# Sixteen graphs written out one after another, and the first layer's experts gated on VectorE instead of TensorE

## The chip, the cores and the metric

The kernel runs on one core of a Trainium2 chip. The metric is the device time of one execution in microseconds (us); for the kernel before it is the median of three runs. Where a time inside an execution is given, it counts from the start of the profiled span.

## What is computed

A batch of 16 graphs of 512 nodes with 256 features goes through two layers, each of them a graph attention followed by a mixture of experts. Only these lines of the reference matter here (layer 0's experts, and the frame around them):

```
x = x + _L0_gnn_ref(_layernorm(x), adj, ...)      # attention over 512 nodes, then elu
x = x + _L0_ffn_ref(_layernorm(x), ...)
x = x + _L1_gnn_ref(_layernorm(x), adj, ...)      # attention, only the 16 largest kept per row
x = x + _L1_ffn_ref(_layernorm(x), ...)           # 8 experts, rows sorted by expert

# _L0_ffn_ref
logits = x @ router_w + router_b
topw, topi = jax.lax.top_k(logits, 2); topw = softmax(topw)
mask = zeros((t, 4)).at[arange(t)[:, None], topi].set(topw)
h = jax.nn.silu(jnp.einsum('td,edh->teh', xf, expert_w) + expert_b)   # all 4 experts, 256 wide
comb = jnp.einsum('te,teh->th', mask, h)
out = comb @ out_w + out_b
y = xf + out
return norm_w * (y / sqrt(mean(y * y) + EPS))
```

So layer 0 computes all four experts for every node and sums them with gates that are zero for two of the four; layer 1 sends each row to its two experts only.

## The kernel before

The execution has two stages. In the first (up to about 1300 us) the graphs are worked through; each is held as four row tiles `t` of 128 nodes, or as two halves `h` of two tiles. It ends by scattering every row to the lists of its two layer-1 experts in memory. In the second stage (from about 1328 us) a loop goes over tiles of 256 sorted rows of one layer-1 expert each. The change touches the first stage only.

Two sets of buffers (`u` = 0 or 1, the number of the graph modulo 2) hold two graphs at a time, so that the later half of one graph's work stands between pieces of the earlier half of the next graph's. What each engine does in which order is written out by hand in the table `CYCLE`: one list of step names for each of TensorE ("tensor"), VectorE ("vector"), ScalarE ("scalar") and GpSimd ("gpsimd"), where the bars divide stretches that belong in turn to the one graph and to the other. `run_graphs` emits a list for each engine: the first graph's opening steps, one round, then a hardware loop (`Fori`) of seven turns with two rounds in each, and the closing steps. Engines meet only through semaphores; each executes its own list strictly in order. In the loop the values waited for are computed from the turn number in registers. The helper `hold` waits for a semaphore and then issues a semaphore increment of its own, which keeps the instructions behind it back.

The steps that the change and the prediction touch, in a graph's order:

- `stats` on VectorE and then GpSimd give the normalisation; `xn0` to `xn3` on TensorE (L708) transpose 128x128 blocks, `xt` on ScalarE (L562) copies them out of the accumulation banks.
- `sd`, `row`, `s`: the attention's scores (L730, L738, L748, L749). `sd0`/`sd1` on VectorE (L1028 to L1040) makes the row parts, which `row` on TensorE turns, ScalarE copies (L602), and `s` adds. `max` on VectorE (L1047) finds the row maxima; `kth` and `keep` select the 16 largest and mask; `exp` on ScalarE; `p` and `attn` on TensorE (L763, L773) transpose the weights and multiply; `elu` on VectorE closes the attention.
- `logits0`, `top0`: layer 0's router; VectorE makes the gates `gate0`.
- `z` on TensorE (L790, L793): the four experts of one row tile, 512 columns in each of two banks; on ScalarE `tanh(z/2)` (L633) into a staging buffer; on VectorE `z`: (tanh + 1) times the bank (L1112), which is SiLU up to a factor of two that sits in the gates.
- `diag` on ScalarE (L598): the identity matrix scaled by each gate, four 128x128 blocks per row tile. `cb` on TensorE (L807): expert outputs times these diagonal blocks, summed over the four experts, which gates, sums and transposes in one.
- `comb` copies the result out, `out` (L816, L818) multiplies by the output weights, `y` adds and squares, `x2` on GpSimd and VectorE (L1117 to L1126) normalises.
- `wh`, `row1`, `s1` and so on: layer 1's attention; `logits1`, `top1`, `choice`, `slots`: its router and the places of the rows; `xn3` makes the rows, `send` on GpSimd scatters them (L527), `split` on GpSimd splits layer-1 weights into two halves of precision; `store` writes x.

The two lines that say how the old SiLU is shared, and the loop of `run_graphs`:

```
eng.activation(staging(("z", t, g)), b[:, :], ACT.Tanh, scale=0.5 / SZ).then_inc(s_tanh[u], 1)
eng.scalar_tensor_tensor(z[:, :], z[:, :], 1.0, bank_of(u, ("z", t, g))[:, :], ALU.add, ALU.mult).then_inc(s_hid[u], 1)

with eng.Fori(0, TURNS - 1) as i:
    both(0, i + 1, i)
    both(1, i + 1, i + 1)
```

## Time and profile before

| what | value |
|---|---|
| median of three runs | 1986.94 us (1986.61 to 1987.15) |
| profiled execution, its own time | 1991.7 us |
| its span from the first to the last instruction | 1989.8 us, so 1.9 us lie around it |
| mean granted TensorE clock | 0.921 of full speed |
| busy share of the span | TensorE 88%, VectorE 68%, ScalarE 58%, GpSimd 31% |
| first stage, from the first `link` to the last `choice` | 34.2 to about 1296 us |
| second stage | about 1328 to 1989.8 us |

The shares are means over two stages with different limits. What the change is worth is to be read from the first stage alone, and there from one round of the pipeline, the time from one graph's start to the next's. Two things are read beside the busy times: the clock that TensorE was granted in a stretch (1.00 is 2.4 GHz, 0.50 is 1.2 GHz), and what an engine's idle time before an instruction ended with; "issue" stands where the trace shows nothing that it waited for.

### The profile page before, as it was taken

The numbers are of one execution on the slowest core, as the hardware profiler recorded it, in microseconds if no ns is written. First come the engines' busy times: TensorE is split into PE (matmuls) and PEld (weight loads), VectorE is DVE, ScalarE is ACT, GpSimd is POOL, SyncE is SP. The second block draws the span as 40 slices with busy tenths as digits, with TensorE's granted clock in tenths as the row PEclk, the third lists the DMA queues.
The fourth block names the chain that finished last, engine by engine and source line by source line (L and its number), as shares of the span: only waits on it lengthen the run. The fifth ranks groups of instructions, "written<-read, shape, count | busy, mean of one in ns | idle before, by whom it ended". The sixth has DMA issues, their size and how long they took to land.

```text
span 1989.8 us, 43321 instructions
## 1 busy us (share of the span) xinstructions
PE 1742.1 (88%) x11692; PEld 1290.0 (65%) x11693; DVE 1343.4 (68%) x4140; ACT 1153.4 (58%) x2666; POOL 614.3 (31%) x645
## 2 busy tenths in 40 slices
PE   3889988988988988997897898529999999999998
PEld 2556566556655655665564575428888888888886
DVE  2487775875876876876876877536666666666665
ACT  1456555655555655565565575316666666666665
POOL 1124223233243243152251241133333333333333
PEclk9889888888889898898898898759999999999999
DMA  4012112022021020120121110033333434343333
GB/s 135 11 43 76 38 50 77 22 65 76 8 81 48 30 86 35 43 86 32 46 76 35 54 44 12 3 118 62 57 61 57 63 54 64 54 64 59 59 59 59
DMA packets 85220, 109.56 MB, mean 55 GB/s; under 512 B 9024, under 2 KB 70336, under 8 KB 85062
## 3 DMA queue, kind: packets, MB, share of 16 engines
q0 software_dynamic: 27136, 36.81, 11.1%
...
## 4 chain that ended last, share of the span: by engine, by line
PE 73%; DVE 11%; issue 8%; ACT 3%; DMA 2%; POOL 1%; SPq 1%; DVEq 0%; POOLq 0%; ACTq 0%
PE bank L870 17%; PE bank L773 12%; PE bank L888 10%; PE bank L793 6%; PE bank L807 6%; PE bank L818 3%; PE bank L755 3%; PE bank L763 3%; PE bank L708 2%; DVE top L1047 2%; PE bank L847 2%; DVE xn L1051 2%; PE bank L885 1%; PE bank L748 1%; PE bank L730 1%
## 5 line engine op out<-in xcount | busy, mean ns | idle before, releaser
L870 PE MATMUL bank<-xt,f1h 128*128 128x256 f16 x2304 | 383.3, 273 | 1.6 <-DVE xt L1217 1.6
L545 POOL DMA_INDIRECT out<-whx,tsel x144 | 224.7, 1560 | 448.2 <-ACT whx L673 351.9
L870 PE MATMUL bank<-xt,f1l 128*128 128x256 f16 x1152 | 315.0, 273 | 0.0
L773 PE MATMUL bank<-whx,S 128*128 128x256 f32 x1024 | 242.3, 384 | 3.5 <-ACT S L614 1.5
L870 PEld LDWEIGHTS bank<-xt,f1h 128*128 x2304 | 226.1, 98 | 28.8 <-issue 2.0
L1230 DVE SCALAR_TENSOR_TENSOR S<-S 128x256 f32<-128x256 f32 x288 | 122.5, 425 | 171.7 <-ACT S L657 167.0
L888 PE MATMUL bank<-f2h,xn 128*128 x1152 | 213.7, 274 | 0.0
L773 PEld LDWEIGHTS bank<-whx,S 128*128 128x128 f32 x1024 | 188.2, 191 | 33.4 <-ACT S L614 8.7
L793 PE MATMUL bank<-ewh,S 128*128 128x512 f16 x512 | 196.0, 426 | 0.0
L506 POOL TENSOR_SCALAR nmean<-mv 128x4 f32<-128x4 f32 x32 | 6.2, 195 | 596.5 <-DVE mv L1015 596.5
L656 ACT ACTIVATE S<-bank,bsel 128x256 f32<-128x256 f32 x288 | 136.5, 474 | 88.6 <-PE bank L870 81.2
L609 ACT ACTIVATE stage<-bank,b 128x512 f32<-128x512 f32 x128 | 88.5, 692 | 159.1 <-DVE S L1074 89.4
L888 PE MATMUL bank<-f2l,xn 128*128 x576 | 157.0, 273 | 0.0
L1232 DVE SCALAR_TENSOR_TENSOR S<-bank,bsel,S 128x256 f32<-128x256 f32 x288 | 139.3, 484 | 10.2
L527 POOL DMA_INDIRECT rows<-pay,slot x128 | 125.3, 979 | 46.7 <-issue 46.7
L657 ACT ACTIVATE S<-bank,bsel 128x256 f32<-128x256 f32 x288 | 134.7, 468 | 0.0
L888 PEld LDWEIGHTS bank<-f2h,xn 128*128 128x128 f16 x1152 | 112.5, 98 | 28.8
L562 ACT ACTIVATE xt<-bank 128x512 f32<-128x512 f32 x128 | 73.8, 597 | 89.8 <-PE bank L708 83.9
L673 ACT ACTIVATE whx<-bank,gsel 128x256 f32<-128x256 f32 x144 | 60.5, 471 | 112.6 <-PE bank L888 111.1
L870 PEld LDWEIGHTS bank<-xt,f1l 128*128 x1152 | 113.1, 98 | 13.4
L793 PEld LDWEIGHTS bank<-ewh,S 128*128 128x128 f16 x512 | 53.8, 105 | 93.2 <-issue 57.1
L1047 DVE MAX8 top<-bank 128x8 f32<-128x512 f32 x128 | 84.1, 692 | 39.6 <-PE bank L749 37.6
...
## 6 DMA issues: line engine op xcount, KB each, us to landing
...
out<-whx,tsel POOLq DMA_INDIRECT x144, 3.8
...
rows<-pay,slot POOLq DMA_INDIRECT x128
```

The lines of the kernel that those rows point to most:

```text
L527: eng.indirect_dma_start(rows, bass.IndirectOffsetOnAxis(slot[:, u, k, t:t + 1], 0), pay[u][:, t, :], None).then_inc(s_scat[u], 16)
L545: eng.indirect_dma_start(out, bass.IndirectOffsetOnAxis(tsel[:, q, s:s + 1], 0), ys[q][:, s, :], None, compute_op=ALU.add).then_inc(s_add, 16)
L656: eng.activation(th[c], pmm[c][:, 0:SLOTS], ACT.Tanh, scale=0.5 / SZ, bias=bsel[:, v, c:c + 1]).then_inc(s_th, 1)
L657: eng.activation(z1[c], pmm[c][:, 0:SLOTS], ACT.Identity, scale=0.5 / SZ * SX / SZ, bias=bsel[:, v, HC + c:HC + c + 1]).then_inc(s_th, 1)
L773: ins = eng.matmul(o[:, 0:D], PT[u][:, t, m, :], val[:, m, :], start=(m == 0), stop=(m == T - 1))
L793: ins = eng.matmul(o[:, :], xh[u][:, s, c, t * P:(t + 1) * P], w[:, c, g * BANK:(g + 1) * BANK], start=False, stop=(c == KC - 1 and s == 1))
L807: ins = eng.matmul(o[:, c * 2 * P + (t % 2) * P:c * 2 * P + (t % 2 + 1) * P], hid[:, f:f + P], DG[u][:, t % 2, e, :], start=(e == 0), stop ...
L870: ins = eng.matmul(pmm[c][:, half * SLOTS:(half + 1) * SLOTS], w[:, bass.ds(e, 1), k, f:f + P].rearrange("p e f -> p (e f)"), gxh[v][:, s, ...
L888: ins = eng.matmul(o, x[q][:, c, s * P:(s + 1) * P], w[:, bass.ds(e, 1), c, :].rearrange("p e f -> p (e f)"), start=False, stop=(c == HC - ...
L1047: did(eng.max(top[:, u, t, :], bank_of(u, ("s", l, t))[:, :]))
L1230: eng.scalar_tensor_tensor(th[c], th[c], 1.0, z1[c], ALU.add, ALU.mult).then_inc(s_silu, 1)
L1232: eng.scalar_tensor_tensor(av[c], pmm[c][:, SLOTS:2 * SLOTS], bsel[:, v, 2 * HC + c:2 * HC + c + 1], th[c], ALU.add, ALU.mult).then_inc(s_ ...
```

## The change

1. The loop is gone. `CYCLE` is now one list per engine with a lag ahead of the names: 0 for the newer graph, 1 for the one before. `run_graphs` goes through 17 rounds in Python, so that all steps of all graphs are written out, with constants for semaphore values and addresses. With constants, `hold` only waits. SyncE's loads of graphs are written out as well.
2. The experts of layer 0: ScalarE computes SiLU in one pass, without VectorE's part. `diag`, `cb` and VectorE's `z` are removed. A new VectorE step `g` multiplies a row tile's four expert outputs by their gates and sums them (one TENSOR_SCALAR, three SCALAR_TENSOR_TENSOR of 128x256), and `comb` on TensorE transposes the sum.
3. The steps stand in another order on every engine, the experts' `z` close together at the end of a round, and a few banks are numbered anew.

```diff
-def runs(first, text):
-
-    return [((first + k) % 2, name) for k, run in enumerate(text.split("|")) for name in run.split()]
+def order(text):
...
 CYCLE = {
-    "tensor": runs(0, """
-        xn0h0 xn0h1 | cb1 z3 | sd0 | cb2 | row0 s0t0 s0t1 s0t2 s0t3 | cb3 outh0 | p0t0 p0t1 | outh1 | attn0t0 p0t2 attn0t1 |
-        xn2h0 | p0t3 attn0t2 attn0t3 | xn2h1 wh0 wh1 wh2 wh3 | xn1h0 | row1 s1t0 s1t1 s1t2 s1t3 | xn1h1 logits0 z0 | p1t0 p1t1
-        attn1t0 p1t2 attn1t1 p1t3 attn1t2 attn1t3 | z1 | xn3h0 xn3h1 | cb0 | logits1 | z2 | choice"""),
...
+    "tensor": order("""
+        0: xn0h0 xn0h1 1: outh1 0: sd0 1: xn2h0 xn2h1 wh0 0: row0 1: wh1 0: s0t0 s0t1 1: wh2 0: s0t2 s0t3 1: wh3 row1 s1t0
+        s1t1 s1t2 0: p0t0 1: s1t3 0: p0t1 attn0t0 p0t2 attn0t1 p0t3 attn0t2 attn0t3 1: p1t0 p1t1 attn1t0 p1t2 attn1t1 p1t3
+        attn1t2 0: xn1h0 xn1h1 1: attn1t3 0: logits0 1: xn3h0 0: z0 z1 z2 1: xn3h1 0: combh0 z3 1: logits1 0: combh1 outh0 1:
+        choice"""),
+    "vector": order("""
+        0: stats0 1: yh1 x2h0 x2h1 0: sd0 1: stats2 0: max0h0 max0h1 1: sd1 0: keep0t0 keep0t1 1: max1h0 0: keep0t2 keep0t3 1:
+        kth0 max1h1 kth1 keep1t0 keep1t1 0: elu0h0 1: keep1t2 0: stats1h0 1: keep1t3 0: elu0h1 stats1h1 xn1h0 xn1h1 xl1h0
+        xl1h1 1: elu1h0 0: logits0 1: elu1h1 0: top0 g0 g1 g2 1: stats3 0: g3 1: logits1 0: yh0 1: top1 slots"""),
+    "scalar": order("""
...
+        pt1t2 attn1t1 pt1t3 0: xh1h0 xh1h1 1: attn1t2 attn1t3 0: top0 z0 z1 z2 1: xt3h0 xt3h1 0: z3 combh0 1: xn3 top1 0:
+        combh1 yh0 1: store"""),
...
             eng.wait_ge(s, v)
-            eng.sem_inc(s_held, 1)
...
+            if not isinstance(v, int):
+                eng.sem_inc(s_held, 1)
+
+        def run_graphs(name_of_engine, step):
+
+
+            for n in range(B + U - 1):
+                for lag, name in CYCLE[name_of_engine]:
+                    if 0 <= n - lag < B:
+                        step(name, (n - lag) % U, (n - lag) // U)
...
-            with eng.Fori(0, TURNS) as i:
+            for i in range(TURNS):
...
-                    for e in range(E0):
-                        ins = eng.activation(DG[u][:, t % 2, e, :], ident[:, :], ACT.Copy, scale=gate0[:, u, t, e:e + 1])
-                    ins.then_inc(s_diag[u], 1)
...
-                        eng.activation(staging(("z", t, g)), b[:, :], ACT.Tanh, scale=0.5 / SZ).then_inc(s_tanh[u], 1)
+                        eng.activation(staging(("z", t, g)), b[:, :], ACT.Silu, scale=1.0 / SZ).then_inc(s_hid[u], 1)
...
-                    for c in range(KC):
-                        for e in range(E0):
-                            hid = stage_of(u, ("z", t, e // 2))
-                            f = (e % 2) * D + c * P
-                            ins = eng.matmul(o[:, c * 2 * P + (t % 2) * P:c * 2 * P + (t % 2 + 1) * P], hid[:, f:f + P],
-                                             DG[u][:, t % 2, e, :], start=(e == 0), stop=(e == E0 - 1))
-                    ins.then_inc(s_cbd[u], 1)
+                elif name.startswith("comb"):
+                    h = int(name[-1])
+                    eng.wait_ge(s_used[u], at(i, 2 * T, USED_FIRST + (2 * h + 2) * 2))
+                    turn_rows(("comb", h), h, comb[u])
...
+                elif name[0] == "g":
+
                     t = int(name[1:])
...
+                        if ex == 0:
+                            ins = eng.tensor_scalar(o, hid, gt, 0.0, ALU.mult, ALU.add)
+                        else:
+                            ins = eng.scalar_tensor_tensor(o, hid, gt, o, ALU.mult, ALU.add)
```

How the instructions now stand is shown at three places; the line numbers behind the change are those of the changed file.

TensorE, before: inside the loop, the second half of a row tile's experts (`z3`, L790 and L793), the next graph's `sd0` (L730) and the diagonal products of the third row tile (L807).

```order
L790 MATMUL bank<-brow,ones 128x512
L793 MATMUL bank<-ewh,S 128x512
L793 MATMUL bank<-ewl,S 128x512
L793 MATMUL bank<-ewh,S 128x512 x2
L793 MATMUL bank<-ewl,S 128x512
L793 MATMUL bank<-ewh,S 128x512
L714 REGISTER_ALU
L730 MATMUL bank<-urw,xt 128x2 x8
L798 REGISTER_ALU
L799 REGISTER_ALU
L320 REGISTER_ALU
L807 MATMUL bank<-S,stage 128x128 x8
```

TensorE now, at the end of a round: the last experts of `z3` (L771), `logits1` (L794), `combh1` (L686, transposes of the gated sum in whx), `outh0` (L784, L786), and the first of `choice` (L803).

```order
L771 MATMUL bank<-ewl,S 128x512
L771 MATMUL bank<-ewh,S 128x512
L794 MATMUL bank<-urw,xt 128x8 x8
L686 MATMUL bank<-ident,whx 128x128 x4
L784 MATMUL bank<-brow,unscale 128x256
L786 MATMUL bank<-ow,xt 128x256 x2
L784 MATMUL bank<-brow,unscale 128x256
L786 MATMUL bank<-ow,xt 128x256 x2
L803 MATMUL bank<-chose,before 128x8
```

The eight products with the diagonals (L807) of each row tile are gone, and four transposes stand there for each half; the register instructions between matmuls are gone too.

ScalarE before, in the round ahead of the loop: `top0` (L628), `attn` and `pt` of the other graph (L619, L620, L614), `diag0` (L598) and `z0` (L633).

```order
L628 ACTIVATE e<-dif 128x4
L619 ACTIVATE S<-bank,rinv 128x256
L620 ACTIVATE S<-bank,rinv 128x256
L614 ACTIVATE S<-bank 128x512
L598 ACTIVATE S<-ident,gate 128x128 x4
L633 ACTIVATE stage<-bank 128x512 x2
```

ScalarE now, from `top0` (L606) of one graph over its `z0` to `z3` (L611) to `top1` of the other (again L606):

```order
L606 ACTIVATE e<-dif 128x4
L611 ACT_TABLE_LOAD
L611 ACTIVATE stage<-bank 128x512 x2
L611 ACTIVATE xin<-bank 128x512 x2
L611 ACTIVATE stage<-bank 128x512 x2
L549 ACTIVATE xt<-bank 128x2x256 x2
L611 ACTIVATE xin<-bank 128x512 x2
L549 ACTIVATE xt<-bank 128x2x256
L576 ACTIVATE pay<-xr,shift,rstd 128x256 x4
L606 ACT_TABLE_LOAD
L606 ACTIVATE e<-dif 128x4
```

The scaled diagonals are gone. A load of the activation table stands ahead of the first SiLU and another ahead of the next exponential; the program has 33 such loads where it had one.

VectorE before, in the same round: the end of `top0` (L1002, L1004), `elu1h0` (L1085, L1090, L967) and `z0` (L1112), and `elu1h1` behind it.

```order
L1002 TENSOR_TENSOR g<-oh,w 128x64
L1004 TENSOR_TENSOR gate<-g 128x32
L1085 SCALAR_TENSOR_TENSOR S<-S 128x2x256
L1090 SCALAR_TENSOR_TENSOR xr<-S,xr 128x512
L967 BN_STATS stats<-xr 128x6 x2
L1112 SCALAR_TENSOR_TENSOR stage<-stage,bank 128x512 x2
L1085 SCALAR_TENSOR_TENSOR S<-S 128x2x256
```

VectorE now, from the end of `top0` (L970, L972) through `g0` to `g3` (L1089, L1091), with the close of `stats3` (L983) ahead of `g3`, to the start of `logits1` (L1115):

```order
L970 TENSOR_TENSOR g<-oh,w 128x64
L972 TENSOR_TENSOR gate<-g 128x32
L1089 TENSOR_SCALAR whx<-stage,gate 128x256
L1091 SCALAR_TENSOR_TENSOR whx<-stage,gate,whx 128x256 x3
L1089 TENSOR_SCALAR whx<-xin,gate 128x256
L1091 SCALAR_TENSOR_TENSOR whx<-xin,gate,whx 128x256 x3
L1089 TENSOR_SCALAR whx<-stage,gate 128x256
L1091 SCALAR_TENSOR_TENSOR whx<-stage,gate,whx 128x256 x3
L983 BN_AGGR mv<-stats 128x2 x4
L1089 TENSOR_SCALAR whx<-xin,gate 128x256
L1091 SCALAR_TENSOR_TENSOR whx<-xin,gate,whx 128x256 x3
L1115 TENSOR_TENSOR lg<-bank,rstd 128x32
```

For each row tile, two instructions over 512 columns became four over 256, each of the last three reading what the one before it wrote.

## Rows read from the trace of the kernel before

**Rows 1.** Stretches of the first stage: start:end and length, then busy us by engine.

```profile
34.20:81.80 47.60, 32.05 (x143) 19.65 (x144) 21.06 (x69) 21.51 (x44) 10.20 (x10) 0.89 0.15 46
...
466.30:621.90 155.60, 135.12 (x756) 92.41 (x756) 112.66 (x364) 89.76 (x198) 48.22 (x61) 0.89 0.16 53
621.90:773.80 151.90, 133.30 (x756) 90.70 (x756) 112.00 (x364) 89.54 (x198) 48.39 (x61) 0.91 0.16 54
1159.60:1296.00 136.40, 106.52 (x589) 74.99 (x585) 89.42 (x295) 69.38 (x155) 31.14 (x44) 0.86 0.08 26
```

**Rows 2.** The loop's branch on TensorE's sequencer: ns min/median/max, first and last start.

```profile
L353 PEldq COMPARE_BRANCH  x7: 83/4688/4924, 308.8 to 1230.4; - x7
```

**Rows 3.** TensorE in order of time (start us, us) where the loop turns.

```profile
467.74 0.90 PE L708 MATMUL bank<-ident,xin 128*128 128x128 f32 x3 [4.34 <-issue]
470.53 1.33 PE L708 MATMUL bank<-ident,xin 128*128 128x128 f32 x5 [1.89 <-issue]
```

**Rows 4.** TensorE in order of time at full clock, from experts to `cb`.

```profile
533.25 0.38 PE L790 MATMUL bank<-brow,ones 3*128 3x512 bf16 x1
...
536.59 1.04 PE L708 MATMUL bank<-ident,xr 128*128 128x128 f32 x8
537.46 1.95 PE L807 MATMUL bank<-S,stage 128*128 128x128 f32 x16
```

**Rows 5.** A stretch in which the granted clock was at its lower level, columns as in the first group.

```profile
584.90:595.10 10.20, 7.63 (x41) 2.76 (x40) 9.21 (x26) 2.93 (x5) 0.00 (x0) 0.50 0.17 54
```

**Rows 6.** TensorE in order of time, just ahead of this stretch.

```profile
579.78 0.65 PE L708 MATMUL bank<-ident,xn 128*128 128x128 f32 x4 [0.35 <-DVE xn L1021]
582.59 0.38 PE L738 MATMUL bank<-identb,dpart 128*3 128x128 bf16 x4 [2.16 <-DVE dpart L1040]
583.73 0.39 PE L748 MATMUL bank<-link,identb 128*128 128x512 bf16 x1 [0.75 <-ACT drow L602]
```

**Rows 7.** VectorE in order of time, parts of one round.

```profile
651.12 0.88 DVE L1124 SCALAR_TENSOR_TENSOR whx<-whx,rr,nw 128x256 f32<-128x256 f32 x2
652.04 0.69 DVE L1126 TENSOR_TENSOR xr<-xr,whx 128x512 f32<-128x512 f32 x1
...
661.59 0.71 DVE L1021 TENSOR_SCALAR xn<-xr,mv,rstd 128x256 f32<-128x256 f32 x2
...
663.24 0.17 DVE L1040 TENSOR_TENSOR dpart<-drest,dpart 128x4 bf16<-128x4 f32 x1
...
665.53 1.33 DVE L1047 MAX8 top<-bank 128x8 f32<-128x512 f32 x2 [0.86 <-PE bank L749]
667.01 0.09 DVE L1051 MATCH_VALUE_LOAD xn<-top,bank 128x8 f32 x1
...
681.63 0.18 DVE L1101 SCALAR_TENSOR_TENSOR lg<-bank,rb 128x16 f32<-128x16 f32 x1
...
684.57 0.68 DVE L1085 SCALAR_TENSOR_TENSOR S<-S 128x512 f32<-128x512 f32 x1
...
686.68 1.27 DVE L1112 SCALAR_TENSOR_TENSOR stage<-stage,bank 128x512 f32<-128x512 f32 x2
```

**Rows 8.** Groups by line and shape: xcount, busy us, mean ns, idle us before them.

```profile
L527 POOL DMA_INDIRECT rows<-pay,slot x128 | 125.3, 979 | 46.7 <-issue 46.7
...
L598 ACT ACTIVATE S<-ident,gate 128x128 f32<-128x128 f32 x256 | 80.6, 399 | 4.9 <-PE bank L807 3.2 <-DVE gate L1004 1.2
...
L1021 DVE TENSOR_SCALAR xn<-xr,mv,rstd 128x256 f32<-128x256 f32 x64 | 35.8, 601 | 0.6 <-POOL rstd L484 0.6
...
L496 POOL TENSOR_TENSOR f1l<-wst,f1h 128x1024 f32 x14 | 30.0, 2142 | 2.4 <-POOL f1h L494 2.4
...
L568 ACT ACT_TABLE_LOAD x1 | 1.3, 1283 | 0.7 <-PEq L1287 0.7
```

**Rows 9.** VectorE in order of time while GpSimd split weights.

```profile
582.38 2.53 DVE L1021 TENSOR_SCALAR xn<-xr,mv,rstd 128x256 f32<-128x256 f32 x2
```

**Rows 10.** VectorE in order of time, the last graph's second `y`.

```profile
1246.90 0.69 DVE L1117 TENSOR_TENSOR whx<-bank,xn 128x512 f32<-128x512 f32 x1 [1.85 <-PE bank L818]
```

More of the change, by code:

```diff
@@ L44 @@
 SLOPE = 0.2
-def runs(first, text):
-    return [((first + k) % 2, name) for k, run in enumerate(text.split("|")) for name in run.split()]
-CYCLE = {
-    "tensor": runs(0, """
-        xn0h0 xn0h1 | cb1 z3 | sd0 | cb2 | row0 s0t0 s0t1 s0t2 s0t3 | cb3 outh0 | p0t0 p0t1 | outh1 | attn0t0 p0t2 attn0t1 |
-        xn2h0 | p0t3 attn0t2 attn0t3 | xn2h1 wh0 wh1 wh2 wh3 | xn1h0 | row1 s1t0 s1t1 s1t2 s1t3 | xn1h1 logits0 z0 | p1t0 p1t1
-        attn1t0 p1t2 attn1t1 p1t3 attn1t2 attn1t3 | z1 | xn3h0 xn3h1 | cb0 | logits1 | z2 | choice"""),
-    "vector": runs(0, """
-        stats0 | z2 | sd0 | z3 | max0h0 max0h1 keep0t0 keep0t1 | yh0 | keep0t2 | yh1 | keep0t3 | x2h0 x2h1 stats2 | elu0h0
-        stats1h0 elu0h1 stats1h1 xn1h0 | sd1 | xn1h1 xl1h0 | max1h0 kth0 | xl1h1 | max1h1 kth1 keep1t0 keep1t1 keep1t2 keep1t3
-        | logits0 top0 | elu1h0 | z0 | elu1h1 stats3 | z1 | logits1 top1 slots"""),
-    "scalar": runs(0, """
-        link xt0h0 xt0h1 | z2 diag2 diag3 z3 combh0 | xn0 row0 exp0t0 exp0t1 | combh1 | exp0t2 exp0t3 pt0t0 | yh0 yh1 | pt0t1
-        attn0t0 pt0t2 | xt2h0 | attn0t1 pt0t3 attn0t2 attn0t3 | xt2h1 wh0 wh1 wh2 wh3 | xh1h0 | row1 | xh1h1 | exp1t0 exp1t1
-        exp1t2 pt1t0 exp1t3 pt1t1 attn1t0 pt1t2 | top0 | attn1t1 pt1t3 | diag0 z0 | attn1t2 attn1t3 xt3h0 xt3h1 | diag1 z1 |
-        xn3 top1 store"""),
-    "gpsimd": runs(1, """
-        split1 | stats0 send split0 | x2h0 x2h1 stats2 | stats1h0 stats1h1 | split2 stats3"""),
@@ new lines, in order @@
+def order(text):
+    steps, lag = [], 0
+    for word in text.split():
+        if word.endswith(":"):
+            lag = int(word[:-1])
+        else:
+            steps.append((lag, word))
+    return steps
+CYCLE = {
+    "tensor": order("""
[8 more added lines that the diff above has]
+    "scalar": order("""
+        0: link xt0h0 xt0h1 1: yh1 xt2h0 0: xn0 row0 1: xt2h1 wh0 wh1 wh2 0: exp0t0 1: wh3 0: exp0t1 1: row1 0: exp0t2 exp0t3
+        pt0t0 pt0t1 attn0t0 pt0t2 attn0t1 1: exp1t0 exp1t1 0: pt0t3 1: exp1t2 pt1t0 exp1t3 0: attn0t2 attn0t3 1: pt1t1 attn1t0
+        pt1t2 attn1t1 pt1t3 0: xh1h0 xh1h1 1: attn1t2 attn1t3 0: top0 z0 z1 z2 1: xt3h0 xt3h1 0: z3 combh0 1: xn3 top1 0:
+        combh1 yh0 1: store"""),
+    "gpsimd": order("""
+        1: x2h0 x2h1 0: stats0 1: stats2 split2 0: send split0 stats1h0 stats1h1 1: stats3 0: split1"""),
@@ L83 @@
 NB_RING, NST = 4, 2
-BANK_AT = {k: n for n, k in enumerate(k for k, b in BANKS if k[0] != "cb")}
+BANK_AT = {k: n for n, (k, b) in enumerate(BANKS)}
 BANK_NO = dict(BANKS)
```

93 lines of the change are left out of this document (33 added, 60 removed).

## The prediction

> **What bounds the kernel now.** I read the table of stretches first. It gives 307.5 us for four graphs in the loop, 76.9 us for a round; in each round TensorE is busy 67.1 us, VectorE 56.2, ScalarE 44.8 [rows 1]. So TensorE leads. The second stage and the 34 us between the stages have the same instructions in both kernels and are left out of the sum.
>
> Two things make TensorE's 67.1 us longer than its work. The granted clock averages 0.90 [rows 1], and since it has only the levels 0.50 and 1.00 it was at the lower one (1.2 GHz) for a fifth of the time, 15.4 us a round. TensorE is busy some 75% of such a stretch [rows 5], so half of that, 5.8 us, is the price, and the work at 2.4 GHz is 61.3 us. The fall comes behind thin stretches: just ahead of the one shown TensorE had waited 0.35, 2.16 and 0.75 us within 4 us [rows 6]. Second, at the loop's turn TensorE stands still with nothing that the trace shows to wait for: 4.34 and 1.89 us [rows 3], its branch taking 4.7 us in six of seven executions [rows 2], the seventh falling out of the loop. That is 6.2 us for two rounds, 3.1 a round. The straight code ahead of the loop has no such wait.
>
> The Trainium skill ("Runtime: NRT & Kernel Launch", Instruction fetch mechanics) says that code is fetched ahead in order, that a taken branch outside the fetched part waits for a fetch, and that full unrolling avoids this. By that rule the whole of this stall goes, and the trace agrees with a 4.7 us branch.
>
> **The change, part by part, in us of one round.**
>
> TensorE: four `cb` of 1.95 us (pipelined, 7.6 together) go, and eight transposes at 0.87 come [rows 4]: 61.3 - 7.6 + 0.9 = 54.6. TensorE stops being the fullest engine.
>
> ScalarE: the diagonals go (80.6 us over 16 graphs, 5.0), two table loads of 1.28 come [rows 8]: 44.8 - 5.0 + 2.6 = 42.4. SiLU over 512 columns I take as long as tanh.
>
> VectorE: four `z` of two instructions go (1.27 a pair [rows 7], 5.0 in all). A `g` is a TENSOR_SCALAR and three SCALAR_TENSOR_TENSOR of 256 columns. No row shows exactly these. The nearest are a TENSOR_SCALAR with two scalars, 0.71 for two (0.36 each) when undisturbed, and L1124 with one scalar, 0.88 for two; an instruction that waits for its predecessor starts 0.04 later [rows 7]. That is 0.36 + 3 x 0.47 = 1.8 a tile, 7.1 for four; net +2.1. Bounds: below, 0.40 for each of the three, 6.2 in all, net +1.2; above, 0.60 for the first, the mean of the same TENSOR_SCALAR over all its executions [rows 8], and 0.50 for the others, 8.4 in all, net +3.4. That mean is high because of GpSimd: while it split weights, a pair took 2.53 instead of 0.71 [rows 9]. I take the undisturbed value, since the splits lie under two or three instructions only.
>
> VectorE's gaps: by the start times some 50 instructions a round start 0.04 behind the one they need, and 17 start 0.15 behind a `hold` (665.53 + 1.33 against 667.01) [rows 7]: 4.6, an estimate. With constants `hold` issues no increment; I take the 0.15 down to 0.05, bounds 0.04 and 0.15, so 2.9 remain (2.7 to 4.6). VectorE's own time is then 56.2 + 2.1 + 2.9 = 61.2, more than TensorE's 54.6: VectorE becomes the pacer.
>
> Its waits, from walking through one round of the new order:
> - `sd0` and `sd1` each send a small result through TensorE (`row`), ScalarE and TensorE (`s`) before `max` can begin. From the end of the last part (663.24 + 0.17) to MAX8 at 665.53 that takes 2.1 now [rows 7]. Behind `sd0` now stands only `stats2` (0.4): wait 1.8, and 0.2 for the next tiles. Behind `sd1` stand `keep0t0 keep0t1` (two passes over 512 columns and a reciprocal, 1.45): wait 0.65.
> - `xn1h1` comes right behind `stats1h1` and waits 0.6 for GpSimd; `xl1h1` waits 0.65 for TensorE and ScalarE.
> - Experts: call the start of `elu1h0` S. VectorE works to S + 7.2 (an `elu` 2.1, `logits0` with `top0` 2.9 [rows 7]). TensorE starts `z0` at S + 2.0 and needs 3.4 a tile (533.25 to 536.59) [rows 4], and SiLU follows within 0.7. `g0` and `g1` find their inputs; the two halves of `z2` come at S + 11.2 and 12.9, those of `z3`, behind two transposes, at 15.5 and 17.2. At 1.8 a tile and with `stats3` ahead of `g3` VectorE waits 0.4, 0.8, 1.3 and 0.8: 3.3.
> - `logits1` and `yh0`, behind TensorE's `logits1`, `combh1` and `outh0`: 1.1.
>
> Sum of waits 8.3; 61.2 + 8.3 = 69.5.
>
> Clock: the walk leaves TensorE with half of 29 to 38 us empty (it waits for `keep1`), as thin as the stretch ahead of the fall in [rows 6]. At 1.2 GHz behind it, `attn1` to `logits0` reach `z0` 2.9 later; a second such place lies around `xn2` at the start of a round, 0.8. Together 3.7: 73.2. But these delays and the walk's waits aren't all additive: VectorE's 56.2 hold some 2.7 of blocks by GpSimd (three splits in two rounds at the 1.8 of [rows 9]), and a block ahead of a wait shortens the wait. I take 1.9 off: **a round of 71.3 us**.
>
> What the reordering moves past queues: `send` (eight DMA issues of 0.98 with gaps of 0.3, 10.2 us [rows 8]) now stands on GpSimd behind `split2` and ahead of `split0` (three passes, the longest 2.1 [rows 8], some 4.2) and `stats1`. Started at about 11, all of it ends near 30, and `stats1h0` is wanted at 37: covered by 7. SyncE's load of x waits for the last `g` of the graph two before, a whole round ahead of its use; the adjacency matrix for the next graph waits for `link`, as now. The table load ahead of `z0` lies while TensorE fills the first bank; the one ahead of `top1` ends as its gap is ready: both cost nothing, and 1.3 each if that cover is gone.
>
> Ends: now the first stage lasts 1296 - 34.2 = 1261.8. In the new one the first graph alone takes 60 (47.6 now [rows 1], plus `z2 z3` and the end of layer 0); then come 15 rounds; the last graph alone needs 53 (from the `y` at 1246.90 [rows 10] to 1296, plus the transposes and `outh1` ahead of it), less 2 for `link`'s place: 111 + 15 x 71.3 = 1180.5, which is 81.3 less than now. The profiled execution's 1991.7 becomes 1910.4; the median lies 4.8 below that execution: **1906 us**. Break-even is a round of 76.7.
>
> **The rivals.**
> A. *Only the work goes.* Waits and clock stay as they are and the removed work comes off in full: 76.9 - 3.1 - 6.7 = 67.1 a round, 1843 us. For it: TensorE leads today. Against: VectorE's 61.2 leaves only 5.9 for all waits, where the walk finds 8.3.
> B. *The table loads and `g` lie in the open.* Both loads exposed (2.6), and `g` at its upper bound (1.3): 75.2 a round, 1964 us. For it: `top1` waits behind `xn3` in ScalarE's queue, and behind it stands `combh1`, for which the next `outh1` waits. Against: the gap that it needs comes no sooner. The Trainium skill ("ScalarE: Activation LUTs", What ACT_TABLE_LOAD costs) adds 1.38 us of drain to the 1.28 of each switch and advises to group functions by table set, which speaks against this change; the trace agrees on 1.28 and shows no switch with its drain. By that figure, an estimate, both loads in the open would be 5.3 a round.
> C. *Slower: the clock feeds on the idle time.* TensorE is busy 54.6 of 71.3 (77%) instead of 67.1 of 76.9 (87%). If the thin places run together, the lower clock holds over 30 us of a round instead of 15.4, experts included. At 75% busy that costs 11 instead of 3.7, a round of 78.6, 2015 us. It decides from 5.4 us beyond my clock term. Against: most waits of TensorE in the walk are under 1.7 us, and the thirteen microseconds of experts run without a pause.
>
> **How the numbers follow.** My forecast, rounds of 69.5 to 73.5: 0.52. A or near it (below 69.5): 0.18. B or near it (73.5 to 76.4): 0.17. C: 0.10. Within 0.2% (4 us, about what a measurement of this kernel can tell from no change): 0.03. Faster: 0.52 + 0.18 + 0.17 = 0.87. The range runs from 1850 (a round of 67.6: the walk without clock loss, blocks hidden in waits) to 1970 (75.6: B, with 0.4 of the `hold` gaps kept); it leaves out a few per cent of A and all of C.
>
> **What would show it right or wrong.** No branch or long "issue" wait on TensorE before 1150 us; 16 rounds between 67 and 76 us; VectorE busy 57 to 60 of each and above TensorE's share of work; L1091 at 0.43 to 0.48 us; MAX8 waiting for `s` by 2 us in each round; table loads of 1.28 that nobody waits for; the clock at 0.5 for 10 to 20 us of a round. The prediction is wrong if TensorE still leads (then A), if ScalarE's `top1` or the first SiLU is what others wait for (B), or if the mean clock falls under 0.8 (C).

## The result, and the profile after

The changed kernel takes 1914.62 us (median of 3 runs, 1912.93 to 1916.59) against 1986.94: a ratio of 0.9637 (95% interval 0.9615 to 0.9659), 72.3 us less. The forecast was 1906, its range 1850 to 1970. The profiled execution took 1912.93 us, its span 1911.1.

ScalarE runs `link` once for each graph, so its starts mark the rounds. The row for its line in the changed kernel:

```profile
L555 ACT ACTIVATE link<-adj x16: 1892/1894/1912, 32.3 to 1097.8; 128x2048 bf16<-128x2048 int32 x16
```

The second starts at 95.1, so a round is (1097.8 - 95.1) / 14 = 71.6 us. The first stage divides into the time to the second `link` (first graph), 14 rounds, and the rest from the sixteenth `link` to the last `choice` on TensorE. For both kernels and the experiments below, in us from such starts (the last column is how much of a round the granted clock stood at 1.2 GHz; after_again is the changed kernel once more, so two profiles of one kernel can differ by 0.4 us a round):

```
                        first   round    last   stage   lower clock
before                   47.6   76.98   135.2   1260.6   15.8
after                    62.8   71.62   119.1   1184.6   15.8
after_again              62.0   72.06   119.7   1190.4   16.6
unroll_only              49.1   73.92   135.0   1219.1   14.1
unroll_no_hold           47.3   74.32   134.8   1222.7   12.2
hold_increments          61.3   72.53   119.9   1196.6   17.3
old_order                48.1   76.26   135.2   1250.8   26.1
old_order_tanh           49.0   73.42   131.4   1208.2   24.4
tanh_no_switch           60.5   71.80   119.0   1184.9   16.3
new_order_old_experts    65.6   78.47   124.7   1288.9   17.3
fill_thin_places         64.5   70.81   115.4   1171.2    4.9
fill_z_early             64.5   69.77   116.7   1158.0    4.6
g_short                  60.3   73.37   121.5   1208.9   19.3
kth0_twice               61.1   72.04   120.2   1189.9   14.6
```

Nearly the whole difference lies in the first stage: 76.0 of the 78.7 us between the two spans. The first `link` starts 1.9 us earlier, and what follows the last `choice` takes 694.3 us for 695.0.

The table of stretches of the changed kernel, two rounds a line, answers to [rows 1] (start:end, length, then busy us of TensorE, its weight loads, VectorE, ScalarE and GpSimd, the granted clock, DMA share and GB/s):

```profile
451.88:594.62 142.74, 125.56 (x643) 79.67 (x646) 115.64 (x381) 86.41 (x171) 47.26 (x61) 0.89 0.17 56
594.62:738.07 143.45, 126.51 (x643) 80.38 (x646) 115.57 (x381) 86.50 (x172) 47.55 (x61) 0.88 0.17 56
```

For a round TensorE is busy 63.0 us where it was 67.1, VectorE 57.8 where it was 56.2, ScalarE 43.2 where it was 44.8. In the first stage no engine has a branch left (the second keeps its loop), and TensorE's stall of 4.34 and 1.89 us [rows 3] is gone.

VectorE in order of time, parts of the round that begins at 594.62:

```profile
607.54 1.34 DVE L1015 MAX8 top<-bank 128x8 f32<-128x512 f32 x2 [3.44 <-PE bank L727]
608.91 0.16 DVE L1020 TENSOR_TENSOR mrow<-top,sd0c 128x2 f32<-128x2 f32 x1
...
615.12 0.70 DVE L1015 MAX8 top<-bank 128x8 f32<-128x512 f32 x1 [0.93 <-PE bank L727]
...
638.44 0.70 DVE L989 TENSOR_SCALAR xn<-xr,mv,rstd 128x256 f32<-128x256 f32 x2
639.73 0.41 DVE L989 TENSOR_SCALAR xn<-xr,mv,rstd 128x256 f32<-128x256 f32 x1 [0.59 <-POOL rstd L471]
...
649.46 0.35 DVE L1089 TENSOR_SCALAR whx<-stage,gate 128x256 f32<-128x256 f32 x1
649.85 1.60 DVE L1091 SCALAR_TENSOR_TENSOR whx<-stage,gate,whx 128x256 f32<-128x256 f32 x3
...
653.83 0.35 DVE L1089 TENSOR_SCALAR whx<-stage,gate 128x256 f32<-128x256 f32 x1 [0.48 <-ACT stage L611]
...
655.55 1.01 DVE L1091 SCALAR_TENSOR_TENSOR whx<-stage,gate,whx 128x256 f32<-128x256 f32 x2 [0.85 <-ACT stage L611]
...
658.14 0.35 DVE L1089 TENSOR_SCALAR whx<-xin,gate 128x256 f32<-128x256 f32 x1 [1.30 <-ACT xin L611]
...
659.87 1.68 DVE L1091 SCALAR_TENSOR_TENSOR whx<-xin,gate,whx 128x256 f32<-128x256 f32 x2 [0.85 <-ACT xin L611]
```

The reader is to see three things. `g0` (649.46 to 651.45, 2.0 us) and `g1` find their inputs ready, as the walk of the prediction had it. The halves of tiles 2 and 3 make VectorE wait 0.48, 0.85, 1.30 and 0.85: 3.5 us for the 3.3 forecast (0.4, 0.8, 1.3, 0.8). The first MAX8 waits 3.4 us for TensorE where the prediction had 1.8; fill_thin_places below shows that the lower clock is what it waits for beyond that.

In the mean of the 14 rounds VectorE is busy 57.6 us, stands in gaps under 0.2 us for 2.9 and in longer waits for 11.1.

ScalarE in order of time around its two table loads:

```profile
645.91 0.20 ACT L606 ACTIVATE e<-dif 128x4 f32<-128x4 f32 x1 [2.06 <-DVE dif L954]
646.13 1.28 ACT L611 ACT_TABLE_LOAD   x1
647.42 1.22 ACT L611 ACTIVATE stage<-bank 128x512 f32<-128x512 f32 x2
...
662.29 1.28 ACT L606 ACT_TABLE_LOAD   x1
664.77 0.20 ACT L606 ACTIVATE e<-dif 128x4 f32<-128x4 f32 x1 [1.20 <-DVE dif L954]
```

The first SiLU starts 0.01 us after its table load ends. The load ahead of `top1` ends 1.2 us before anything is there for it, but only in every other round. In the rounds between, VectorE and ScalarE in order of time at the same place, one fence each:

```profile
734.71 0.15 DVE L954 TENSOR_TENSOR dif<-m 128x4 f32<-128x4 f32 x1
...
736.53 0.69 DVE L1100 TENSOR_TENSOR whx<-bank,xn 128x512 f32<-128x512 f32 x1 [1.05 <-PE bank L786]
```

```profile
734.66 1.28 ACT L606 ACT_TABLE_LOAD   x1
735.96 0.20 ACT L606 ACTIVATE e<-dif 128x4 f32<-128x4 f32 x1
```

The input of the exponential, `dif`, is there at 734.86, 1.1 us before the load ends. The first SiLU is held up too: the last matmul of its bank,

```profile
645.91 0.38 PE L771 MATMUL bank<-ewh,S 128*128 128x512 f16 x1
```

ends at 646.29, and the SiLU starts at 647.42. Whether these delays cost anything is what tanh_no_switch tests.

Two stretches of the changed kernel's round at the lower clock, and the one between them, columns as above:

```profile
599.00:606.00 7.00, 5.39 (x22) 3.83 (x22) 4.78 (x17) 3.18 (x8) 4.60 (x9) 0.53 0.29 111
...
610.00:614.00 4.00, 1.94 (x11) 1.03 (x10) 3.56 (x14) 3.21 (x7) 3.09 (x4) 0.88 0.33 119
614.00:620.00 6.00, 6.00 (x16) 2.32 (x17) 4.61 (x9) 2.75 (x5) 5.52 (x5) 0.50 0.13 45
```

The clock is low some 5 to 12 and 18 to 29 us into a round, around `xn2` and behind `row1`. Ahead of the second fall TensorE was busy 1.94 of 4 us.

### The profile page after: what moved, and what is told of

Read it like the earlier page. It is cut to its first block, busy times and chain, and to the rows that moved or that the text cites. A ratio compares the mean times of both kernels' runs of the same rounds, so it can differ in the third digit from the quotient of the medians.

```text
span 1911.1 us, 37517 instructions
## 1 busy us (share of the span) xinstructions
PE 1672.7 (88%) x10779; PEld 1199.2 (63%) x10797; DVE 1363.7 (71%) x4268; ACT 1127.2 (59%) x2442; POOL 605.2 (32%) x645
## 3 DMA queue, kind: packets, MB, share of 16 engines
q0 software_dynamic: 27136, 36.81, 11.5%
## 4 chain that ended last, share of the span: by engine, by line
PE 63%; DVE 23%; ACT 4%; issue 4%; POOL 3%; DMA 2%; SPq 1%; POOLq 0%; ACTq 0%; DVEq 0%
PE bank L838 18%; PE bank L856 10%; PE bank L771 9%; PE bank L733 4%; PE bank L751 4%; PE bank L686 3%; DVE S L1042 2%; PE bank L727 2%; DVE stats L935 2%; PE bank L768 2%; DVE stage L1040 2%; PE bank L726 2%; DVE xr L1058 2%; PE bank L815 2%; PE bank L741 2%
## 5 line engine op out<-in xcount | busy, mean ns | idle before, releaser
L751 PE MATMUL bank<-whx,S 128*128 128x256 f32 x1024 | 266.5, 407 | 40.4 <-ACT S L592 40.4
L751 PEld LDWEIGHTS bank<-whx,S 128*128 128x128 f32 x1024 | 200.5, 206 | 77.9 <-ACT S L592 50.3
L771 PE MATMUL bank<-ewh,S 128*128 128x512 f16 x512 | 176.0, 385 | 0.0
L469 POOL TENSOR_SCALAR ve<-mv 128x4 f32<-128x4 f32 (+1 forms) x80 | 23.6, 294 | 320.1 <-DVE mv L983 317.5
L592 ACT ACTIVATE S<-bank 128x512 f32<-128x512 f32 x128 | 78.4, 614 | 66.4 <-PE bank L741 66.4
L597 ACT ACTIVATE S<-bank,rinv 128x256 f32<-128x256 f32 x128 | 62.0, 484 | 81.9 <-PE bank L751 81.9
```

Of the source, the lines that this page charges most:

```text
L592: eng.activation(PT[u][:, t, :, :], b[:, :].rearrange("p (k n) -> p k n", k=T), ACT.Copy).then_inc(s_pt[u], 1)
L751: ins = eng.matmul(o[:, 0:D], PT[u][:, t, m, :], val[:, m, :], start=(m == 0), stop=(m == T - 1))
L771: ins = eng.matmul(o[:, :], xh[u][:, s, c, t * P:(t + 1) * P], w[:, c, g * BANK:(g + 1) * BANK], start=False, stop=(c == KC - 1 and s == 1))
```

## The experiments

Twelve kernels were run. They ran in three groups, each beside the kernel before, whose medians were 1992.1 us (unroll_only, unroll_no_hold, old_order, tanh_no_switch), 1988.8 (after_again, new_order_old_experts, fill_thin_places, old_order_tanh) and 1987.5 (the other four). Ratios to it are safer than times.

**unroll_only.** The kernel before with its two loops written out and nothing else.

```
-            with eng.Fori(0, TURNS - 1) as i:
+            for i in range(TURNS - 1):
```

> The kernel before with its graph loop (and SyncE's) written out, nothing else: old order, old experts, hold still issues its increment. My theory: the stall at the loop's turn, 6.2 us at each of six turns (4.34 and 1.89 us of TensorE), lies on the path, since TensorE leads there and nothing covers it: 37 us less, 1950 us. Rival: the engines behind TensorE catch up in its slack and the turn costs less than 15 us: 1972 or more. A third: straight code brings fetch stalls of its own, then no gain.

Measured: 1946.64 us, ratio 0.9768 (0.9729 to 0.9806). The round is 73.92 us, 3.06 less than before, and the prediction's term for the loop's stall was 3.1. Of the 76.0 us of the stage, 41.5 come from this alone. The register instructions between the matmuls go with the loop; no run separates them from the stall.

**unroll_no_hold.** The same, and `hold` issues no increment when its value is a constant.

```
-            eng.sem_inc(s_held, 1)
+            if not isinstance(v, int):
+                eng.sem_inc(s_held, 1)
```

> As unroll_only, and hold only waits. My theory: a hold costs VectorE 0.1 us more than a plain wait, 17 a round, but TensorE leads in the old order, so most of it stays hidden: 0 to 8 us less than unroll_only. Rival: VectorE's time counts in the old order too: 1.7 us a round, 27 us less than unroll_only.

Measured: 1948.45 us, ratio 0.9773 (0.9741 to 0.9805): no gain. In the old order the increments cost nothing that can be measured.

**hold_increments.** The other way round: the changed kernel with the increment behind each `hold` again.

```
-            if not isinstance(v, int):
-                eng.sem_inc(s_held, 1)
+            eng.sem_inc(s_held, 1)
```

> The changed kernel with the increment put back behind each hold, whose value is now a constant (17 a round on VectorE). Theory, by the term of the prediction: 0.1 us for each on VectorE's path, 1.7 us a round less what lies in its waits, 10 to 26 us more: 1925 to 1940 us. Rival: the increment hides in the wait or in the semaphore's round trip of the next instruction, as unroll_only beside unroll_no_hold has it in the old order (1946.6 and 1948.5 us): no difference, 1912 to 1918 us.

Measured: 1924.15 us, ratio 0.9679 (0.9659 to 0.9699), some 8 us above the changed kernel by the ratios; a round is 72.53. VectorE in order of time with the increments:

```profile
611.96 1.34 DVE L1014 MAX8 top<-bank 128x8 f32<-128x512 f32 x2 [3.07 <-PE bank L726]
613.45 0.16 DVE L1019 TENSOR_TENSOR mrow<-top,sd0c 128x2 f32<-128x2 f32 x1
```

From the end of MAX8 to the next instruction it is 0.15 us; in the changed kernel's rows above (607.54 + 1.34 to 608.91) it is 0.03. So the local price is 0.12, near the prediction's 0.10 (0.15 to 0.05). In the mean of the 14 rounds VectorE stands in gaps under 0.2 us for 4.3 us with the increments and 2.9 without, 1.4 more, while its longer waits sum to 10.7 instead of 11.1. What is left is about the 0.5 to 0.9 by which the round is longer (against after_again and the first profile). The edit puts the increments back on GpSimd and SyncE as well, which no run separates.

**old_order.** The new experts (SiLU, `g`) in the old order, unrolled, without the increments.

```
-    stats0 | z2 | sd0 | z3 | max0h0 max0h1 keep0t0 keep0t1 | yh0 | ...
+    stats0 | g2 | sd0 | g3 | max0h0 max0h1 keep0t0 keep0t1 | yh0 | ...
```

> The changed kernel (written out, SiLU in one pass, step g on VectorE) with the steps in the old order: g in the places of z, comb in the places of cb, diag gone. SiLU now stands between exponentials, six table loads a round in place of two. My theory: the loads and VectorE's waits cost more in this order than in the new one; rounds of 73 to 76 us, 1935 to 1985 us. Rival: the gain came from the removed work alone, whatever the order: 1905 to 1925 us.

Measured: 1978.92 us, ratio 0.9937 (0.9905 to 0.9969): of the unrolling's gain three quarters are lost again. Groups of this kernel on ScalarE and VectorE, idle time at the end of the row:

```profile
L604 ACT ACT_TABLE_LOAD x46 | 59.0, 1283 | 0.9
L1046 DVE SCALAR_TENSOR_TENSOR S<-S 128x512 f32<-128x512 f32 x64 | 43.7, 683 | 46.0 <-ACT S L591 46.0
L1082 DVE TENSOR_SCALAR whx<-xin,gate 128x256 f32<-128x256 f32 x32 | 15.8, 493 | 32.0 <-ACT xin L604 32.0
L1082 DVE TENSOR_SCALAR whx<-stage,gate 128x256 f32<-128x256 f32 x32 | 11.3, 354 | 15.0 <-ACT stage L604 14.2
```

There are 93 loads in 16 graphs, 46 of them ahead of a SiLU and the rest (46, and one at the start) ahead of the function that follows it: in this order exponentials of the other graph stand between the four `z`. VectorE stands idle for 93.0 us ahead of `elu` (L1046) and `g` (L1082), nearly all of it for ScalarE. How much of that the loads make, the next kernel shows.

**old_order_tanh.** The same with tanh in SiLU's place, which needs no load; the experts' values differ by that.

> As old_order, with tanh in place of SiLU, so that the expert values differ from the reference's and no table is switched. Theory of the loads: in the old order the 108 loads, almost seven a round, lie between exponentials that others wait for; without them the time falls by 25 us or more below old_order (ratio to before 0.981 or less). Rival: the loss in the old order is VectorE's chain of g alone, and the loads are hidden: within 5 us of old_order.

Measured: 1935.57 us, ratio 0.9727 (0.9695 to 0.9759). The loads cost this order 0.9937 - 0.9727 = 0.0210, some 42 us. The same groups of VectorE without them:

```profile
L1046 DVE SCALAR_TENSOR_TENSOR S<-S 128x512 f32<-128x512 f32 x64 | 43.6, 681 | 25.2 <-ACT S L591 25.2
L1082 DVE TENSOR_SCALAR whx<-xin,gate 128x256 f32<-128x256 f32 x32 | 12.5, 392 | 25.8 <-ACT xin L604 25.8
L1082 DVE TENSOR_SCALAR whx<-stage,gate 128x256 f32<-128x256 f32 x32 | 10.6, 331 | 3.3 <-ACT stage L604 3.3
```

They sum to 54.3 us, 38.7 less. Most of the wait ahead of the first half of `g` (25.8 of 32.0) isn't the loads'. Without the loads the new experts stand 0.5% below unroll_no_hold even in the old order, about as much as the two intervals allow.

**tanh_no_switch.** The changed kernel with tanh in SiLU's place.

```
-  ACT.Silu, scale=1.0 / SZ
+  ACT.Tanh, scale=1.0 / SZ
```

> The changed kernel with tanh in place of SiLU, so that the expert values differ from the reference's; tanh stands in the same table as the exponential, so no table is switched in the first stage. My theory (the loads lie under TensorE's first experts and ahead of a gap that isn't ready): 1911 to 1916 us, within 4 us of the changed kernel. Rival B: the loads lie in the open, 1.3 to 2.6 us a round: 1875 to 1895 us.

Measured: 1911.34 us, ratio 0.959 (0.9557 to 0.9623), beside 0.9637 and 0.963 for the changed kernel. The round is 71.80 us against 71.62. What two loads a graph cost in the new order is at most the 8 to 9 us between these ratios (3 to 6 by the times), and the intervals overlap; the rounds show none of it (after_again has 72.06). In this kernel the first activation of `z0` starts 1.1 us sooner in a round, and so does the exponential of `top1` in every other round. But `g0` stands behind `top0` in VectorE's order, and `y` waits for `outh0`, 1.05 us with the loads and 1.05 without. So the loads cost nothing because nobody waits for what they hold up.

**new_order_old_experts.** The new order with the old experts (tanh, (1 + tanh) times z on VectorE, diagonals of gates on ScalarE, `cb` on TensorE).

```
-    ... 0: z0 z1 z2 1: xn3h1 0: combh0 z3 1: logits1 0: combh1 outh0 1:
+    ... 0: z0 z1 z2 1: xn3h1 0: cb0 cb1 z3 1: logits1 0: cb2 cb3 outh0 1:
```

> Written out, holds that only wait, the new order on every engine, but the experts of the kernel before: tanh on ScalarE, VectorE's z, diag and cb (cb0 cb1 behind z2, cb2 cb3 behind logits1). My theory: the new order was made for a table that must not be switched between exponentials and for a fuller VectorE; with the old experts TensorE has 61.3 us of work and leads as in the old order, so the order alone brings little over unroll_no_hold: 1935 to 1960 us. Rival: the order is where the gain comes from, whatever the experts: 1915 to 1930 us.

Measured: 2016.08 us, ratio 1.0132 (1.0099 to 1.0166), 1.3% slower than before although the loop is gone. Groups of VectorE over four of its rounds (452 to 768 us), idle time at the end of the row:

```profile
L1105 DVE SCALAR_TENSOR_TENSOR xin<-xin,bank 128x512 f32<-128x512 f32 x16 | 10.6, 686 | 15.0 <-ACT xin L626 15.0
L1105 DVE SCALAR_TENSOR_TENSOR stage<-stage,bank 128x512 f32<-128x512 f32 x16 | 10.3, 684 | 22.4 <-ACT stage L626 22.4
L1110 DVE TENSOR_TENSOR whx<-bank,xn 128x512 f32<-128x512 f32 x8 | 5.4, 675 | 13.6 <-PE bank L811 13.6
```

That is 9.4 us of a round waiting for tanh and 3.4 for `outh`. In unroll_no_hold, the same experts in the old order, it is 3.4 and 4.0. With the four `z` in one piece their chain (matmul, tanh, product, `cb`) stands in the open; the old order spread them. Where `diag` and `cb` stand was chosen for this kernel, so another place might cost less. Neither half of the change is worth much alone: 0.0210 of loads in the one case, this chain in the other.

**after_again.** The changed kernel beside the next kernels.

> The changed kernel as it is, as the partner of the other kernels on this chip: 1912 to 1920 us.

Measured: 1917.05 us, ratio 0.963 (0.9598 to 0.9662).

**fill_thin_places.** The changed kernel with 20 matmuls a round whose results are overwritten, ahead of waits where TensorE is thinly used.

```
+                        if l:
+                            fill(o, 4)
                     eng.wait_ge(s_part[u], at(i, 2, l + 1))
```

> The changed kernel with 19 matmuls of 128x512 a round (0.22 us each at full clock) put into banks that the next real step overwrites, ahead of the waits where TensorE stands thin: sd0, xn2h0, xn2h1, row1, s1t0, attn0t3, attn1t1. Theory of the clock: the two falls of a round (some 17 us of it at 1.2 GHz) come from these thin places and lie partly on the path; with them filled the mean clock of the first stage rises from 0.89 above 0.95, and a round gets 1 to 3 us shorter: 1870 to 1900 us. Rival: the waits are VectorE's and the clock costs nothing: then the fillers change nothing or cost what they take, 1915 to 1940 us.

Measured: 1899.87 us, ratio 0.9551 (0.9518 to 0.9584). The middle of the first stage, with the extra matmuls and, below it, in the changed kernel:

```profile
95.00:1080.00 985.00, 882.47 (x4745) 550.77 (x4757) 818.83 (x2630) 602.95 (x1186) 326.69 (x418) 0.97 0.16 55
```

```profile
95.00:1080.00 985.00, 864.28 (x4404) 550.80 (x4417) 794.39 (x2610) 597.69 (x1174) 316.54 (x412) 0.89 0.17 55
```

More work makes the kernel faster: the clock goes from 0.89 to 0.97, and the first MAX8 of a round starts 11.5 us into it instead of 12.8 (means of 14). The lower clock shrinks by 10.9 us a round and the round by 0.8 (1.25 against the 72.06 of after_again).

The round alone hides what the clock cost. VectorE's waits over 0.2 us fall by 2.1 us a round, from 11.1 to 9.0, nearly all of it at the MAX8s that wait for `s`. But VectorE's busy time rises by 1.2 us, though it has the same work: more of its instructions now run into passes of GpSimd's. The largest case, VectorE and GpSimd in order of time, one fence each:

```profile
603.37 1.34 DVE L1028 MAX8 top<-bank 128x8 f32<-128x512 f32 x2 [1.89 <-PE bank L739]
...
608.54 0.69 DVE L1051 SCALAR_TENSOR_TENSOR S<-stage,S 128x512 f32<-128x512 f32 x1
...
616.05 2.60 DVE L1051 SCALAR_TENSOR_TENSOR S<-stage,S 128x512 f32<-128x512 f32 x1
```

```profile
615.52 2.59 POOL L483 TENSOR_TENSOR f1l<-wst,f1h 128x1024 f16<-128x1024 f32 x1
```

The same instruction takes 0.69 us alone and 2.60 beside the pass, in 7 of the 14 rounds. So of 2.1 us that the clock gave back, 1.2 went to these collisions.

**fill_z_early.** The same, and `z0` of the one graph ahead of `xn3h0` of the other in TensorE's order.

```
-        ... 1: attn1t3 0: logits0 1: xn3h0 0: z0 z1 z2 ...
+        ... 1: attn1t3 0: logits0 z0 1: xn3h0 0: z1 z2 ...
```

> The kernel of fill_thin_places with one more edit: in TensorE's order z0 of the one graph stands ahead of xn3h0 of the other, which waited some 0.4 us for elu1h0 in the changed kernel's trace. Theory: the experts' leg paces the end of a round, so that their matmuls are ready that much sooner, 0.5 to 1 us a round and so 7 to 15 us less than fill_thin_places: 1885 to 1895 us, ratio to the kernel before 0.948 to 0.953. Rival: xn3h0 is needed as early by top1 and the choice, and what z0 gains is lost there: the time of fill_thin_places, some 1900 us, ratio 0.955. The 20 extra matmuls a round of that kernel (their count was given there as 19) write banks that are overwritten at once.

Measured: 1885.31 us, ratio 0.9484 (0.9464 to 0.9504), a round of 69.77: another 1.04. This is a version that beats both kernels, by 1.5% the changed one. TensorE in order of time, fill_thin_places first:

```profile
640.45 0.66 PE L686 MATMUL bank<-ident,xr 128*128 128x128 f32 x4 [0.43 <-DVE xr L1071]
641.04 0.39 PE L781 MATMUL bank<-brow,ones 3*128 3x512 bf16 x1
```

```profile
631.76 0.38 PE L781 MATMUL bank<-brow,ones 3*128 3x512 bf16 x1
...
635.10 0.60 PE L686 MATMUL bank<-ident,xr 128*128 128x128 f32 x4
```

In the first the experts (L781) wait behind the four transposes and their wait, 0.43 + 0.59 = 1.02 us. In the second `z0` comes first and the transposes find their input ready. The mean round gains as much, 1.5 us in one half of the rounds and 0.6 in the other: the experts' matmuls pace its end.

**g_short.** The changed kernel with the odd experts' instruction of each `g` over 8 columns, which leaves out nearly all of these experts' part of the sum.

```
+                        if ex % 2:
+                            o, hid = o[:, 0:8], hid[:, 0:8]
```

> The changed kernel with two of the four instructions of each g (the odd experts') over 8 columns instead of all: it leaves out nearly all of those two experts' part of the sum, and some 2.3 us of VectorE's work a round (eight instructions of about 0.35 us less 0.06 each). Theory: g is paced by TensorE's expert matmuls and ScalarE's SiLU, and only what stands behind the last z of a round counts, 0.3 to 0.6 us a round, 5 to 12 us in all: 1903 to 1911 us. Rival: VectorE's queue paces the round here, so that its work counts in full, 2.3 us a round over 15 rounds, 35 us: some 1880 us.

Measured: 1934.8 us, ratio 0.9732 (0.9711 to 0.9754): less work, and 19 us slower by the ratios. Neither theory had this. GpSimd and VectorE in order of time at the end of one of its rounds, one fence each:

```profile
671.42 2.17 POOL L483 TENSOR_TENSOR f1l<-wst,f1h 128x1024 f16<-128x1024 f32 x1
```

```profile
670.53 3.09 DVE L1095 SCALAR_TENSOR_TENSOR whx<-xin,gate,whx 128x256 f32<-128x256 f32 x2 [0.28 <-ACT xin L611]
...
678.44 0.69 DVE L1104 TENSOR_TENSOR whx<-bank,xn 128x512 f32<-128x512 f32 x1 [2.72 <-PE bank L786]
```

and the same place in the changed kernel:

```profile
661.35 2.19 POOL L483 TENSOR_TENSOR f1l<-wst,f1h 128x1024 f16<-128x1024 f32 x1
```

```profile
661.47 0.18 DVE L1115 TENSOR_TENSOR lg<-bank,rstd 128x32 f32<-128x32 f32 x1
661.68 1.90 DVE L1118 TENSOR_TENSOR lg<-lg,rb 128x32 f32<-128x32 f32 x1
```

The VectorE instruction under the last pass of GpSimd's split ends with that pass: at 663.58 against 663.54 in the changed kernel, where it is a small one of `logits1` (1.90 us for 32 columns), and at 673.62 against 673.59 in g_short, where it is the last of `g3`. Both are so in 7 of 7 such rounds. There `combh1` waits for it, and behind it `outh0`, so that the next `y` waits 2.72 us. The Trainium skill ("GPSIMD Engine Reference", Specifications) says that GpSimd shares its SBUF interfaces with VectorE and contends with VectorE instructions that have two SBUF inputs; both instructions held here have two, and the trace agrees. L1115, which has one input there and one in an accumulation bank, starts in the same pass of the changed kernel and isn't held (0.18 us).

The collision is in every other round, since there is one `split1` for two graphs: these take 75.1 us (72.5 in the changed kernel, 72.7 in after_again). The others take 71.6 (70.7 and 71.4), so that 2.3 us less of `g` gained nothing there either, in line with fill_z_early: `g` follows the experts' matmuls. The lower clock also lasts longer here, 19.3 us a round for 15.8; no run separates that from the collision.

**kth0_twice.** The changed kernel with `kth0` done twice, once into a tile that nobody reads.

```
+                        if h == 0:
+                            did(eng.max(spare[:, u, t, :], rest_of(t)))
                         did(eng.max(top2[:, u, t, :], rest_of(t)))
```

> The changed kernel with two MAX8 more in kth0 (some 0.6 us each), whose results nobody reads: 1.2 us more of VectorE's work a round, in the stretch behind sd1 where VectorE's row in the trace shows no wait. Theory: VectorE paces the round from sd1 to the elus, so the whole 1.2 us counts, 18 us over 15 rounds: some 1932 us. Rival: TensorE paces that stretch (it has 63 us of a round of 71.6) and VectorE has slack: 0 to 5 us, 1914 to 1920 us.

Measured: 1920.83 us, ratio 0.9675 (0.9653 to 0.9697), 8 to 9 us more by the ratios and 4 to 6 by the times, nearer to the rival's. The two kinds of rounds differ. In the one, VectorE in this kernel, in the round whose `link` starts at 595.35:

```profile
622.89 0.68 DVE L1033 MAX8 spare<-xn 128x8 f32<-128x512 f32 x1
623.48 0.68 DVE L1034 MAX8 top<-xn 128x8 f32<-128x512 f32 x1
...
640.26 0.70 DVE L990 TENSOR_SCALAR xn<-xr,mv,rstd 128x256 f32<-128x256 f32 x2
```

The norm of `xn1` starts 44.9 us into the round, the mean of the seven rounds of this kind; in the changed kernel it is 43.6 (43.8 in the round above, 638.44 - 594.62): up to here the added 1.2 us count in full. In the other kind the changed kernel has a wait behind `kth1` to hide it in:

```profile
700.21 0.69 DVE L1040 SCALAR_TENSOR_TENSOR stage<-stage,S 128x512 f32<-128x512 f32 x1 [1.79 <-ACT S L588]
```

Those rounds take 70.8 us against 70.7 (71.4 in after_again), the first kind 73.3 against 72.5 (72.7), so that 0.6 to 0.8 of the 1.2 reach the round. Each theory holds in every other round: VectorE paces the stretch from `sd1` to the `elu`s in one kind, and in the other it waits there for ScalarE's exponentials. What holds these up wasn't tested.

## Why the prediction was right, and where it was off

- **The loop's stall, 3.1 us a round.** Right, and confirmed by itself: 3.06 (unroll_only). The Trainium skill's rule on taken branches ("Runtime: NRT & Kernel Launch", Instruction fetch mechanics), named in the prediction, agrees: with the loops written out no such stall is left.
- **TensorE's work.** Predicted 54.6 at full clock; measured 63.0 busy with 15.8 us at the lower clock, of which TensorE was busy some 88% (5.39 + 6.00 of the 13 us shown) at half the pace. That is 6.9, an estimate, and 56.1 remain.
- **VectorE's work, +2.1.** Measured 57.8 - 56.2 = +1.6 (57.6 and +1.2 in the mean of 14 rounds). L1089 takes 0.35 and an undisturbed L1091 0.49 (0.36 and 0.47 taken), so `g` is 7.3 us a round, 2.3 more than `z` was. Part of the missing 0.7 is that GpSimd holds it less: what its instructions take beyond the median of their kind sums to 2.6 us a round before (the prediction had 2.7 of such blocks) and to 2.1 now, an estimate. The rest isn't traced.
- **Its gaps.** 4.6 now and 2.9 behind the change were taken; gaps under 0.2 us sum to 4.2 and 2.9. Putting the increments back costs 1.4 there, of which 0.5 to 0.9 reach the round in the new order and nothing in the old one.
- **Waits, 8.3 without the clock.** In the round shown those over 0.2 us sum to 9.9 (8.4 in the rows above, and 0.24, 0.22, 0.37 and 0.64 that aren't shown), in the mean to 11.1. The order of the walk was right, and its four waits at the experts within 0.1. The first MAX8 waits 3.4 instead of 1.8, but 1.9 once the thin places are filled: the walk had it right at full clock. The last term, 1.1 behind `outh0`, is there mostly in every other round.
- **The clock, 3.7 us a round.** Wrong place for most of it. The prediction had it low behind `keep1`, at 29 to 38 us, and 2.9 paid for in `attn1` to `logits0`; only the smaller place, around `xn2`, was right. It is low at 5 to 12 and 18 to 29 us, its length unchanged from before (15.8), and it is paid for at the MAX8s at the start of a round. Taking away 10.9 us of it takes 2.1 off VectorE's waits, so that all 15.8 cost some 3.0, an estimate; the size was near. In the round only 0.8 to 1.25 of the 2.1 show, since VectorE is held 1.2 us longer beside GpSimd's passes.
- **Table loads, nothing.** Right in the price, wrong in the reason. The cover that the prediction named isn't there for the first load (the bank is full 1.1 us before the load ends), and for the second only in every other round. They cost nothing because `g0` and `y` wait for something else (tanh_no_switch). It is a property of the order: in the old one they cost 42 us.
- **"VectorE becomes the pacer."** This step doesn't stand as put. It paces the middle of every other round; the ends are paced by TensorE's experts, since `z0` sooner shortens the round (fill_z_early) and 2.3 us less of VectorE's work doesn't (g_short).
- **The sum.** A round of 71.3 was predicted, 71.62 measured: work 58.3, gaps 2.9 and waits 10.1 (8.3 + 3.7 - 1.9) against 57.6, 2.9 and 11.1. That the total is within 0.3 is in part luck: the work came out 0.7 too large and the waits 1.0 too small, and the 1.9 taken off had no row of its own. The first graph takes 62.8 instead of 60, the last 47.5 behind the fifteenth round instead of 51: 62.8 + 15 x 71.62 + 47.5 = 1184.6 against 1180.5.
- **The rivals.** A (67.1 us a round) fell to the waits, as argued. B's two loads are late, as it had it, but cost nothing, and `g` is near the value taken. C, the clock feeding on idle time, did not come in the new order: TensorE is busy 88% of a round (63.0 of 71.6) as it was before (67.1 of 76.9), and the time at the lower clock did not grow. In the old order that time did grow: with the new experts it is 24.4 us a round (old_order_tanh) and with the loads 26.1, where the old experts had 12.2 (unroll_no_hold). Whether idle time made it grow wasn't tested.

What stays open: why the lower clock's stretches lie where they do, and how much of the 34.5 us beyond the unrolling is the order's and how much the experts'. The two do not add up singly: by the stage times the experts alone lose 28 us against unroll_no_hold (and gain 14.5 without their table loads), the order alone loses 66, both together gain 38.
